# Taking ten of 1,591 edge-tile gathers from GpSimd's queue and giving their rows to SyncE

## The chip, the cores and the metric

One Trainium2 chip, one of its eight cores. The metric is the device time of one execution in microseconds, as the median over several runs. Queues are named after the engine that issues them: POOL is GpSimd, SP is SyncE, DVE is VectorE, ACT is ScalarE, PE is TensorE, PEld its weight loads. A "q" behind a name (SPq, DVEq) is that engine's sequencer: register work, semaphores and the issuing of DMAs.

## The reference, cut to what matters

12,500 nodes with 256 features and 212,500 edges (200,000 random ones and one loop per node), sorted by destination. Each node is normalised; then three parts are added up:

```python
msg = XW[src] * norm[:, None]
z_local = jax.ops.segment_sum(msg, dst, num_segments=n) + b_gcn     # a row per edge, summed by destination
z_global = beta / n * (H @ HtH @ W_V)
x = x + normalize(relu(z_local + z_global)) + linear_attention(xn)
x = x + shared_mlp(layernorm(x)) + gated_experts(layernorm(x))      # 4 experts, top 2
```

The change touches only the fetching of rows for `z_local`: for each edge the row of its source node, 256 values.

## The kernel before, in words

**Table.** The first stage writes `table` to memory: for each node its scaled row, split into three bfloat16 parts of 256 columns that add up to the float32 value, so 768 values or 1,536 bytes per node.

**Edges.** 128 edges are an edge tile; `K` = 7 tiles are a group (896 edges whose destinations lie in a window of `W` = 64 nodes). There are 238 groups; the first `NS` = 10 take another way, the other 228 are gathered: 227 of seven tiles and a last one of two, 1,591 tiles. The source indices lie in SBUF, `sidx`, one column per tile.

**Gather.** `pool_group` (L293 to L305) runs on POOL, one indirect DMA per tile (L303): each fetches 128 rows into one of 14 slots of `G`, seven for even groups and seven for odd ones. POOL's program is unrolled over all 228 groups. Before tile 0 of group g it waits until PE has used the first four tiles of group g-2 (semaphore `half`), and before tile 4 until PE is through with that group (`agg`).

**Aggregation.** `pe_group` (L314 to L328) waits for the group's gathers, for its one-hot matrices `oh` (DVE, L309) and for the bank, and then does 42 small matmuls (L322): 7 tiles, 3 parts, 2 halves of the features, each with the gathered rows as weights and the one-hot matrix as moving data. DVE then adds the result into the window of `zT` (L337), after a register load of the window's place (L287).

**Pairs.** The last stage handles 98 node tiles in `NP` = 49 pairs. Step j runs part b of pair j (the MLP: lines L783 to L953) interleaved with part a of pair j+1 (local and global products, normalisation, lines L655 to L769), and the transposes of pair j+2 (L628). Groups of edges stand at fixed places in a step ("a", "b", "c", "d"): three of `PAT` = (3, 3, 3, 2, 3, 3, 3, 2) groups per step over eight steps (`RUN`), five times over (`NPB`), 40 pairs with 110 groups (`BG` = 22 each time), then seven pairs with `END` = (3, 3, 3, 3, 4, 4, 3) groups and two with none. Groups 95 to 204 lie in the 40 pairs, 205 to 227 in the end. On SP, PE, ACT and DVE the middle of this is a hardware loop.

**SP in the pairs.** `sp_a` (L604 to L613) loads the two node tiles of pair j+2, once `y` of pair j is complete (DVE, L712); ACT scales them (L619). `sp_b_out` (L955 to L960) stores the two tiles of pair j-1 once DVE has added them up (`oo`, L953). Each is two DMAs of 128 rows. SP executes its program in order. The buffer `wkv` (8 KB per partition) holds weights of an earlier stage and isn't used by the pairs.

Of the kernel before, what the change touches and what calls it, by code (L numbers as in the profile page):

```python
# [22 lines left out]
N, E = 12500, 212500  # L23
# [61 lines left out]
LANDS = 3  # L85
HALF = 4


# [22 lines left out]
def build(nc, x, src_t, dst_t, dst_rows, w_kvT, w_q, w_oT, w_V, w_gcn, b_gcn, b_out, sW1, eW1, sW2, eW2,  # L111
# [7 lines left out]
    with ctx:  # L119
# [132 lines left out]
        M0 = mp[:, 0, 480:484].rearrange("p (h a) -> p h a", h=2)  # L252
        M1 = mp[:, 0, 484:492].rearrange("p (h a) -> p h a", h=2)
        bns = wg[:, :, :].rearrange("p c n -> p (c n)")[:, 0:(NCH - NCA) * CH * 6].rearrange("p (n v) -> p n v", v=6)
        pb = [ctx.enter_context(nc.psum_tensor(f"bank{i}", [P, 512], F32)) for i in range(8)]
# [21 lines left out]
        for stashed, loose in (("s_src", "g_idx"), ("s_raw", "g_gat"), ("s_ohT", "g_e"), ("s_lk", "g_sum"), ("s_c", "g_ch"),  # L277
                               ("s_oh", "g_copy"), ("s_agg", "g_ztr"), ("s_acc", "g_zcp")):
            S[stashed] = S[loose]
# [13 lines left out]
        def pool_group(pool, g, k=K):  # L293

            s = g % 2
            wait(pool, S["half"], g - 1)
            stand(pool)
            for j in range(k):
                if j == HALF:
                    wait(pool, S["agg"], g - 1)  # L300
                    stand(pool)
                n = (g + NS) * K + j
                pool.indirect_dma_start(G[:, s * K + j, :], None, table,  # L303
                                        bass.IndirectOffsetOnAxis(ap=sidx[:, n:n + 1], axis=0)
                                        ).then_inc(S[f"gat{s}"], 16)  # L305
# [7 lines left out]

        def pe_group(pe, g, it, s, k=K):  # L314
            pe.wait_ge(S[f"gat{s}"], it * (16 * K) + 16 * k)
            pe.wait_ge(S["oh"], g + 1)
            wait(pe, S["acc"], g - 1)
            for j in range(k):
                for part in range(3):
                    for c in range(2):  # L320
                        o_ = part * D + c * P
                        last = nc.tensor.matmul(AGG[s][:, c, :], G[:, s * K + j, o_:o_ + P], oh[:, s, j, :],  # L322
                                                start=(j == 0 and part == 0 and c == 0),
# [625 lines left out]
        def dve_b_out(dve, j, it, s):  # L949
            wait(dve, S[f"st{s}"], it * 32)  # L950
            for t in range(2):
                dve.wait_ge(S["pout"], 2 * j + 2)
                nc.vector.tensor_tensor(oo[:, s, t, :], yy[:, s, t, :], OPS[t], ALU.add).then_inc(S["oo"], 1)  # L953

        def sp_b_out(sp, j, s, last=False):  # L955
            for t in range(2):
# [76 lines left out]
        def groups_of(b, r):  # L1033

            first = GQ1 - NS + sum(PAT[:r])
            return [(b * BG + g, b * (BG // 2) + g // 2, g % 2) for g in range(first, first + PAT[r])]

        def groups_of_end(n):
# [3 lines left out]
            first = GQ1 - NS + NPB * BG + sum(END[:n])  # L1042
            return [(g, g // 2, g % 2) for g in range(first, first + END[n])]

# [42 lines left out]
        def _(sp):  # L1087
# [65 lines left out]
            def fast():  # L1153
# [26 lines left out]
                sp_a(sp, 1, 1)  # L1180
                sp_a(sp, 2, 0)
                sp_a(sp, 3, 1)
                sp_b_out(sp, 0, 0)
                with sp.Fori(1, NP // 2 - 1) as it:
                    for s in range(2):
                        sp_a(sp, it * 2 + (s + 2), s)
                        sp_b_out(sp, it * 2 + (s - 1), 1 - s)
                for j in range(NP - 3, NP):
                    pairs_end(j)
                sp_b_out(sp, NP - 1, (NP - 1) % 2, True)  # L1190
# [751 lines left out]
        def _(pe):  # L1942
# [107 lines left out]
            def pair(j, it, s, groups):  # L2050
# [3 lines left out]
                def group(place):  # L2054
                    if place in at_:
                        g, turn, slot = at_[place]
                        pe_group(pe, g, turn, slot, size_of(g))

# [129 lines left out]
```

## Time and profile before

| | us |
|---|---|
| median of 3 runs | 2276.59 (2274.48 to 2277.54) |
| profiled execution, its own time | 2269.17 |
| span of the profiled execution, first to last instruction | 2266.1 |
| PE busy | 1888.7 (83%) |
| POOL busy | 1618.2 (71%) |
| DVE busy | 1386.6 (61%) |
| ACT busy | 958.8 (42%) |

The profiled execution is 7.4 us (0.33%) below the median of the runs; 3.1 us of it lie outside the span. Register work, semaphores and the issuing of DMAs are not counted as busy, so SP has no row there. An "issue" wait is time in which an engine waited for nothing that the profile shows. Times in the views count from the start of the span.

### The profile page before, as it was taken

What the parts mean: (1) busy time and instruction counts of PE and PEld (TensorE: products, weight loads), DVE (VectorE), ACT (ScalarE), POOL (GpSimd) and SP (SyncE); (2) the same over time, 40 slices, a digit from 0 to 9 for tenths busy, and PEclk for the clock granted to TensorE, in tenths of its full rate; (3) what the DMA queues carried; (4) which work ended last, traced back from release to release, by engine and by line L of the source; (5) the groups of instructions that cost most, each with busy time, mean ns of one, the idle gap of its engine ahead of it and who ended that gap; (6) DMA issues with size and microseconds to landing.
All of it is one profiled execution on the core that took longest, in us unless ns stands there. A gap on an engine that the chain in (4) does not pass through costs nothing.

```text
span 2266.1 us, 51654 instructions
## 1 busy us (share of the span) xinstructions
PE 1888.7 (83%) x16790; PEld 1361.2 (60%) x16790; DVE 1386.6 (61%) x4849; ACT 958.8 (42%) x2528; POOL 1618.2 (71%) x1694
## 2 busy tenths in 40 slices
PE   4008988998888998858999898898989999998787
PEld 4005665666566666546667666676767666676555
DVE  9796555665556555435666666666666666665554
ACT  8774444444444444313334344434434443443323
POOL 7747777777777777777777777777777777777760
PEclk9999999999999999978999999999999999999989
DMA  9896666666666666655666666666566666666650
GB/s 332 282 364 210 197 175 192 198 193 197 178 190 197 194 186 171 192 168 162 180 172 178 181 175 176 173 181 178 171 181 173 176 181 174 178 174 176 177 159 15
DMA packets 186393, 425.34 MB, mean 188 GB/s; under 512 B 36323, under 2 KB 102926, under 8 KB 186110
## 3 DMA queue, kind: packets, MB, share of 16 engines
q0 software_dynamic: 107072, 331.26, 51.2%
q1 hardware_dynamic: 79038, 90.56, 12.1%
q8 instruction: 147, 2.41, 0.4%
q14 instruction: 136, 1.11, 0.2%
HBM read 380.41 MB, written 41.28 MB: 186 GB/s over the span
## 4 chain that ended last, share of the span: by engine, by line
POOL 41%; issue 23%; PE 21%; DMA 6%; DVE 5%; SPq 1%; ACT 1%; DVEq 0%; POOLq 0%; ACTq 0%
POOL G L303 41%; PE bank L481 4%; DMA G<-table,sidx 3%; PE bank L322 3%; PE bank L794 3%; DMA table<-G 2%; PE bank L662 2%; PE bank L945 1%; SPq L1096 1%; PE bank L527 1%; PE bank L417 1%; PE bank L655 1%; DMA zT<-in_x 1%; PE bank L913 1%; PE bank L942 1%
## 5 line engine op out<-in xcount | busy, mean ns | idle before, releaser
L303 POOL DMA_INDIRECT G<-table,sidx x1591 | 1514.6, 952 | 542.9 <-issue 524.1
L322 PE MATMUL bank<-oh,G 128*128 128x64 bf16 x9546 | 339.7, 198 | 192.3 <-DMA G<-table,sidx 187.4
L322 PEld LDWEIGHTS bank<-oh,G 128*128 128x128 bf16 x9546 | 320.9, 101 | 239.1 <-DMA G<-table,sidx 123.7
L481 PE MATMUL bank<-wkv,arena 128*128 128x512 f32 x784 | 366.5, 612 | 0.0
L794 PE MATMUL bank<-arena,w 128*128 128x256 f32 x1176 | 285.2, 394 | 0.0
L794 PEld LDWEIGHTS bank<-arena,w 128*128 128x128 f32 x1176 | 227.1, 197 | 56.1 <-issue 24.2
L481 PEld LDWEIGHTS bank<-wkv,arena 128*128 128x128 f32 x784 | 148.6, 200 | 148.7 <-issue 148.7
L803 ACT ACTIVATE arena<-bank,hb 128x256 f32<-128x256 f32 x294 | 122.9, 469 | 248.5 <-PE bank L794 248.4
L507 DVE TENSOR_REDUCE arena<-arena 128x16 f32<-128x1024 f32 x98 | 119.4, 1219 | 160.2 <-ACT arena L492 159.5
L662 PE MATMUL bank<-mp,arena 128*128 128x512 f32 x392 | 186.7, 599 | 0.0
L309 DVE TENSOR_TENSOR oh<-dloc,bank 128x448 bf16<-128x448 f32 (+1 forms) x228 | 139.9, 613 | 6.0 <-issue 5.9
L337 DVE TENSOR_TENSOR zT<-zT,bank 128x128 f32 x228 | 65.3, 286 | 108.6 <-PE bank L322 73.1
L527 PEld LDWEIGHTS bank<-arena 128*128 128x128 f32 x784 | 101.3, 192 | 38.7 <-issue 36.8
L489 ACT ACTIVATE arena<-bank 128x512 f32<-128x512 f32 x98 | 58.5, 597 | 148.4 <-PE bank L481 148.4
L433 DVE SCALAR_TENSOR_TENSOR arena<-arena 128x8 f32<-128x8 f32 (+2 forms) x199 | 33.0, 166 | 134.1 <-ACT arena L740 66.5
L945 PE MATMUL bank<-w,arena 128*128 128x256 f32 x392 | 113.4, 413 | 0.0
L655 PE MATMUL bank<-wg,arena 128*128 128x256 f32 x392 | 107.8, 398 | 3.9 <-issue 3.9
L346 POOL DMA_INDIRECT w<-in_x,sidx x70 | 86.2, 1231 | 33.2 <-issue 17.3
L527 PE MATMUL bank<-arena 128*128 128x128 f32 x784 | 104.8, 277 | 1.8 <-DVE arena L517 1.8
L811 DVE TENSOR_TENSOR arena<-bank,gbB 128x8 f32<-128x8 f32 x49 | 8.2, 167 | 155.8 <-PE bank L783 155.8
L492 ACT ACTIVATE arena<-bank 128x512 f32<-128x512 f32 x98 | 58.5, 597 | 105.3 <-PE bank L481 105.3
L662 PEld LDWEIGHTS bank<-mp,arena 128*128 128x128 f32 x392 | 72.2, 194 | 51.0 <-issue 48.2
(263 smaller groups left out, 3023.2 us busy)
## 6 DMA issues: line engine op xcount, KB each, us to landing
G<-table,sidx POOLq DMA_INDIRECT x1591
arena<-in_x SPq DMA_DIRECT2D x194, 128.0 KB
table<-G SPq DMA_DIRECT2D x49, 384.0 KB, 5.1
out_rows<-arena SPq DMA_DIRECT2D x97, 128.0 KB
zT<-in_x SPq DMA_DIRECT2D x13, 896.0 KB, 14.4
arena<-stash SPq DMA_DIRECT2D x10, 896.0 KB, 5.9
stash<-w POOLq DMA_DIRECT2D x23, 384.0 KB, 5.6
arena<-srow SPq DMA_DIRECT2D x10, 448.0 KB, 4.8
```

Of the source, the lines that this page charges most:

```text
L303: pool.indirect_dma_start(G[:, s * K + j, :], None, table, bass.IndirectOffsetOnAxis(ap=sidx[:, n:n + 1], axis=0)).then_inc(S[f"gat{s}"], 16)
L309: nc.vector.tensor_tensor(oh[:, s, 0:k, :], dloc[:, ds((g + NS) * K, k)].unsqueeze(2).to_broadcast([P, k, W]), COLS[s].unsqueeze(1).to_bro ...
L322: last = nc.tensor.matmul(AGG[s][:, c, :], G[:, s * K + j, o_:o_ + P], oh[:, s, j, :], start=(j == 0 and part == 0 and c == 0), stop=(j == ...
L346: pool.indirect_dma_start(land[:, slot, j, :], None, x, bass.IndirectOffsetOnAxis(ap=sidx[:, t + j:t + j + 1], axis=0)).then_inc(S[f"sg{sl ...
L481: last = nc.tensor.matmul(pb[bank][:, :], ttk[:, s, c, :], wkv[:, c, half * INNER:(half + 1) * INNER], start=(c == 0), stop=(c == 1))
L507: nc.vector.tensor_reduce(msum, sq, AX, ALU.add).then_inc(ch, 1)
L527: last = nc.tensor.matmul(pb[4][:, h * P:h * P + P], vs[:, s, h * P:h * P + P], ks[:, s, h * P:h * P + P], start=False, stop=False, skip_g ...
L655: nc.tensor.matmul(pb[2][:, t * D:t * D + D], ag[:, t, c * P:c * P + P], wg[:, c, :], start=(c == 0), stop=(c == 1))
L662: last = nc.tensor.matmul(pb[3 + t][:, :], ttf[:, t, c * P:c * P + P], mp[:, c, :], start=(c == 0), stop=(c == 1))
L794: last = nc.tensor.matmul(H1PS[m], w1[:, c, m, :], uT[:, c, :], start=(c == 0), stop=(c == 1))
L803: nc.scalar.activation(h1[:, m, :], H1PS[m], ACT.Relu, bias=hb[:, m:m + 1]).then_inc(S["h1e"], 1)
L945: last = nc.tensor.matmul(OPS[t], h2[:, 1 + r, o_:o_ + P], w3[:, 1 + r, :], start=False, stop=(r == 1))
```

## The change

Ten of the 1,591 tiles are no longer gathered by POOL. They are the last tiles (j = 6) of ten groups: in each of the five rounds of eight pairs the first group of pair 5, and the first group of pair 1 of the round after it (the last of these in the END pairs). POOL's program skips them, and the counts that PE waits for are lowered to match (`gathers_to`).

SP fetches their rows instead. Once, ahead of the pairs, ten small DMAs bring the ten index columns into partition 0, as rows of `row_i` (in the second part of `wkv`). Then in each of the 40 pairs, after `sp_a` and `sp_b_out`, `sp_rows` fetches 32 rows (a quarter of a tile): four times it loads eight indices into registers and issues eight DMAs of one row each, 1,536 bytes to one partition of `rowed`, two slots in the first part of `wkv`. Four pairs fill a slot. Rows of pairs 0 to 3 of a round are used in pair 5, those of pairs 4 to 7 in pair 1 of the next round. PE's groups in question read their last tile from there, after one more wait (`rowg0`, `rowg1`). Before the first row of a slot SP waits until PE has used the slot's last contents. SP's loop over two pairs becomes a loop over eight.

```diff
--- before.py
+++ after.py
@@ -84,6 +84,11 @@
 SCHUNKS = [(t, min(SCH, NSE - t)) for t in range(0, NSE, SCH)]
 LANDS = 3
 HALF = 4
+RT = 2 * NPB
+RR = P // (RUN // 2)
+RB = 8
+ROWED = {GQ1 - NS + b * BG + sum(PAT[:RUN // 2 + 1]): 2 * b for b in range(NPB)}
+ROWED.update({GQ1 - NS + b * BG + PAT[0]: 2 * b - 1 for b in range(1, NPB + 1)})
 
 
 def limits_hold():
@@ -251,6 +256,9 @@
         r0, r1, T1 = (mp[:, 0, 470 + 2 * k:472 + 2 * k] for k in range(3))
         M0 = mp[:, 0, 480:484].rearrange("p (h a) -> p h a", h=2)
         M1 = mp[:, 0, 484:492].rearrange("p (h a) -> p h a", h=2)
+        wflat = wkv[:, :, :].rearrange("p c n -> p (c n)")
+        rowed = [wflat[:, n * 3 * D // 2:(n + 1) * 3 * D // 2].bitcast(BF16) for n in range(2)]
+        row_i = wflat[0:1, 3 * D:3 * D + RT * P].bitcast(I32)
         bns = wg[:, :, :].rearrange("p c n -> p (c n)")[:, 0:(NCH - NCA) * CH * 6].rearrange("p (n v) -> p n v", v=6)
         pb = [ctx.enter_context(nc.psum_tensor(f"bank{i}", [P, 512], F32)) for i in range(8)]
 
@@ -275,7 +283,7 @@
 
             "g_idx g_gat g_e g_ch g_sum g_copy g_sc g_zero g_clear g_ztr g_zld g_zcp g_oh g_ab g_dps").split()}
         for stashed, loose in (("s_src", "g_idx"), ("s_raw", "g_gat"), ("s_ohT", "g_e"), ("s_lk", "g_sum"), ("s_c", "g_ch"),
-                               ("s_oh", "g_copy"), ("s_agg", "g_ztr"), ("s_acc", "g_zcp")):
+                               ("s_oh", "g_copy"), ("rowi", "g_sc"), ("rowg0", "g_clear"), ("rowg1", "g_zld"), ("s_agg", "g_ztr"), ("s_acc", "g_zcp")):
             S[stashed] = S[loose]
 
         def stand(e):
@@ -299,6 +307,8 @@
                 if j == HALF:
                     wait(pool, S["agg"], g - 1)
                     stand(pool)
+                if g in ROWED and j == K - 1:
+                    continue
                 n = (g + NS) * K + j
                 pool.indirect_dma_start(G[:, s * K + j, :], None, table,
                                         bass.IndirectOffsetOnAxis(ap=sidx[:, n:n + 1], axis=0)
@@ -311,15 +321,18 @@
                                     COLS[s].unsqueeze(1).to_broadcast([P, k, W]),
                                     ALU.is_equal).then_inc(S["oh"], 1)
 
-        def pe_group(pe, g, it, s, k=K):
-            pe.wait_ge(S[f"gat{s}"], it * (16 * K) + 16 * k)
+        def pe_group(pe, g, it, s, k=K, m=None, gathers=None):
+            pe.wait_ge(S[f"gat{s}"], it * (16 * K) + 16 * k if gathers is None else gathers)
             pe.wait_ge(S["oh"], g + 1)
             wait(pe, S["acc"], g - 1)
+            if m is not None:
+                pe.wait_ge(S[f"rowg{m[1]}"], m[0] * (16 * P) + 16 * P)
             for j in range(k):
+                of = G[:, s * K + j, :] if m is None or j < K - 1 else rowed[m[1]]
                 for part in range(3):
                     for c in range(2):
                         o_ = part * D + c * P
-                        last = nc.tensor.matmul(AGG[s][:, c, :], G[:, s * K + j, o_:o_ + P], oh[:, s, j, :],
+                        last = nc.tensor.matmul(AGG[s][:, c, :], of[:, o_:o_ + P], oh[:, s, j, :],
                                                 start=(j == 0 and part == 0 and c == 0),
                                                 stop=(j == k - 1 and part == 2 and c == 1),
                                                 skip_group_check=True)
@@ -952,6 +965,26 @@
                 dve.wait_ge(S["pout"], 2 * j + 2)
                 nc.vector.tensor_tensor(oo[:, s, t, :], yy[:, s, t, :], OPS[t], ALU.add).then_inc(S["oo"], 1)
 
+        def sp_row_indices(sp):
+            for g, m in ROWED.items():
+                n = (g + NS) * K + K - 1
+                sp.dma_start(row_i[:, m * P:(m + 1) * P], src_t[:, n:n + 1].rearrange("p o -> o p"),
+                             allow_slow_non_contiguous=True).then_inc(S["rowi"], 16)
+            sp.wait_ge(S["rowi"], 16 * RT)
+
+        def sp_rows(sp, b, r):
+
+            m, slot, at_ = b * 2 + r // (RUN // 2), r // (RUN // 2), r % (RUN // 2) * RR
+            if at_ == 0 and not constant(b, 0):
+                earlier = (b - 1) * BG + sum(PAT[:RUN // 2 + 1]) if slot == 0 else b * BG + PAT[0]
+                sp.wait_ge(S["agg"], earlier + (GQ1 - NS + 1))
+            for q_ in range(at_, at_ + RR, RB):
+                nodes = nc.values_load_multi_w_load_instructions(
+                    row_i[0:1, ds(m * P + q_, RB)], [mybir.EngineType.SP], min_val=0, max_val=N - 1,
+                    skip_runtime_bounds_check_because="sources are nodes, and the table holds them all")[1]
+                for k, n in enumerate(nodes):
+                    sp.dma_start(rowed[slot][q_ + k:q_ + k + 1, :], table[ds(n, 1), :]).then_inc(S[f"rowg{slot}"], 16)
+
         def sp_b_out(sp, j, s, last=False):
             for t in range(2):
                 sp.wait_ge(S["oo"], 2 * j + t + 1)
@@ -1033,14 +1066,32 @@
         def groups_of(b, r):
 
             first = GQ1 - NS + sum(PAT[:r])
-            return [(b * BG + g, b * (BG // 2) + g // 2, g % 2) for g in range(first, first + PAT[r])]
+            return [(b * BG + g, b * (BG // 2) + g // 2, g % 2, rows_of(b, r) if g == first else None,
+                     gathers_to(b, r, g)) for g in range(first, first + PAT[r])]
+
+        def rows_of(b, r):
+
+            if r == RUN // 2 + 1:
+                return b, 0
+            if r == 1 and not constant(b, 0):
+                return b - 1, 1
+            return None
+
+        def gathers_to(b, r, g):
+
+            each, so_far = BG // 2 * K, g // 2 * K + size_of(g if constant(b, 0) else b * BG + g)
+            for at_, run in ((GQ1 - NS + sum(PAT[:RUN // 2 + 1]), 0), (GQ1 - NS + PAT[0], 1)):
+                if g % 2 == at_ % 2 and not (run and constant(b, 0)):
+                    each, so_far = each - 1, so_far - (g >= at_ and (run or not constant(b, NPB))) + run
+            return b * (16 * each) + 16 * so_far
 
         def groups_of_end(n):
 
             if n >= len(END):
                 return []
             first = GQ1 - NS + NPB * BG + sum(END[:n])
-            return [(g, g // 2, g % 2) for g in range(first, first + END[n])]
+            return [(g, g // 2, g % 2, rows_of(NPB, n) if g == first and n == 1 else None,
+                     gathers_to(NPB, n, g - NPB * BG) ) for g in range(first, first + END[n])]
 
         def places(groups):
 
@@ -1178,15 +1229,23 @@
                 sp.wait_ge(S["hth"], NT)
                 sp_a(sp, 0, 0)
                 sp_a(sp, 1, 1)
-                sp_a(sp, 2, 0)
-                sp_a(sp, 3, 1)
-                sp_b_out(sp, 0, 0)
-                with sp.Fori(1, NP // 2 - 1) as it:
-                    for s in range(2):
-                        sp_a(sp, it * 2 + (s + 2), s)
-                        sp_b_out(sp, it * 2 + (s - 1), 1 - s)
-                for j in range(NP - 3, NP):
-                    pairs_end(j)
+                sp_row_indices(sp)
+
+                def pair(j, s, b, r):
+                    if not constant(j, NP - 2) and not constant(j, NP - 1):
+                        sp_a(sp, j + 2, s, constant(j, NP - 3))
+                    if not constant(j, 0):
+                        sp_b_out(sp, j - 1, 1 - s)
+                    if not constant(b, NPB):
+                        sp_rows(sp, b, r)
+
+                for r in range(RUN):
+                    pair(r, r % 2, 0, r)
+                with sp.Fori(1, NPB) as b:
+                    for r in range(RUN):
+                        pair(b * RUN + r, r % 2, b, r)
+                for j in range(NPB * RUN, NP):
+                    pair(j, j % 2, NPB, j - NPB * RUN)
                 sp_b_out(sp, NP - 1, (NP - 1) % 2, True)
 
             def general():
@@ -2053,8 +2112,8 @@
 
                 def group(place):
                     if place in at_:
-                        g, turn, slot = at_[place]
-                        pe_group(pe, g, turn, slot, size_of(g))
+                        g, turn, slot, m, gathers = at_[place]
+                        pe_group(pe, g, turn, slot, size_of(g), m, gathers)
 
                 if more:
                     pe_a_local(pe, j + 1, 0)
```

## Rows read from the trace of the kernel before

**Rows 1.** The page: busy time, and the chain by engine.

```profile
PE 1888.7 (83%) x16790; PEld 1361.2 (60%) x16790; DVE 1386.6 (61%) x4849; ACT 958.8 (42%) x2528; POOL 1618.2 (71%) x1694
...
POOL 41%; issue 23%; PE 21%; DMA 6%; DVE 5%; SPq 1%; ACT 1%; DVEq 0%; POOLq 0%; ACTq 0%
```

**Rows 2.** Two stretches: length, busy PE, PEld, DVE, ACT, POOL (instructions), clock, DMA share, GB/s.

```profile
1040.00:2030.00 990.00, 914.13 (x8115) 672.74 (x8116) 638.35 (x2544) 400.03 (x1121) 737.99 (x775) 0.98 0.62 177
2030.00:2206.00 176.00, 143.98 (x1329) 105.95 (x1328) 96.72 (x386) 58.66 (x168) 129.40 (x137) 0.93 0.60 172
```

**Rows 3.** Line L303 on POOL, in the 40 pairs; durations in ns.

```profile
L303 POOL DMA_INDIRECT G<-table,sidx x775: 940/946/1215, 1040.0 to 2029.6; - x194
...
  issue: 241.8, 746
  PE bank L322: 10.5, 29
```

**Rows 4.** Waits in the 40 pairs: total us, times, longest.

```profile
PE bank L322 <- DMA G<-table,sidx: 62.7, 44, 5.4
```

**Rows 5.** Timeline of POOL: start, duration, instruction, idle before it.

```profile
1556.43 0.95 POOL L303 DMA_INDIRECT G<-table,sidx  x1 [0.30 <-issue]
1557.68 0.95 POOL L303 DMA_INDIRECT G<-table,sidx  x1 [0.30 <-issue]
```

**Rows 6.** Timeline of PE at the same place.

```profile
1559.70 1.39 PE L322 MATMUL bank<-oh,G 128*128 128x64 bf16 x42 [2.10 <-DMA G<-table,sidx]
```

**Rows 7.** Timeline of POOL, one long gap.

```profile
1605.14 0.94 POOL L303 DMA_INDIRECT G<-table,sidx  x1 [2.65 <-issue]
```

**Rows 8.** Timeline of PE near the end.

```profile
2205.24 1.40 PE L322 MATMUL bank<-oh,G 128*128 128x64 bf16 x42 [1.93 <-DMA G<-table,sidx]
```

**Rows 9.** Timeline of SP's DMA issues, one pair and a half.

```profile
1519.98 0.98 SPq L612 DMA_DIRECT2D arena<-in_x  x2
1525.76 1.05 SPq L960 DMA_DIRECT2D out_rows<-arena  x2
1542.87 0.98 SPq L612 DMA_DIRECT2D arena<-in_x  x2
```

**Rows 10.** Line L612 on SP, in the 40 pairs; durations in ns.

```profile
L612 SPq DMA_DIRECT2D arena<-in_x x80: 332/355/1049, 1052.1 to 2012.2; - x80
L612 SPq FUSED_REGOPS  x78: 60/60/66, 1075.0 to 2012.1; - x78
L612 SPq MOVE arena<-in_x x78: 29/29/29, 1075.1 to 2012.2; - x78
```

**Rows 11.** Line L960 on SP, in the 40 pairs.

```profile
L960 SPq DMA_DIRECT2D out_rows<-arena x80: 344/355/1450, 1057.4 to 2018.1; - x80
```

**Rows 12.** Line L1092: constants, the first of them a single row of 952 bytes.

```profile
L1092 SPq DMA_DIRECT2D wkv<-in_c_limit x1: 329/329/329, 1.7 to 1.7; - x1
...
L1092 SPq DMA_DIRECT2D rank<-in_c_rank x1: 432/432/432, 2.9 to 2.9; - x1
```

**Rows 13.** Line L287: register loads of one word from SBUF, DVE.

```profile
L287 DVEq TENSOR_LOAD <-base_i x238: 297/305/334, 184.3 to 2215.9; - x119
L287 DVEq FUSED_REGOPS  x142: 46/46/71, 331.1 to 2013.7; - x142
```

**Rows 14.** Line L1055: SP's one register load.

```profile
L1055 SPq TENSOR_LOAD <-flag_i x1: 469/469/469, 167.5 to 167.5; - x1
```

**Rows 15.** Timeline of ACT: scaling of the tiles that SP loaded.

```profile
1529.92 1.09 ACT L619 ACTIVATE arena<-arena,cb,c 128x256 f32<-128x256 f32 x2
```

**Rows 16.** Timeline of SP just ahead of the pairs.

```profile
959.50 1.77 SPq L612 DMA_DIRECT2D arena<-in_x  x4
```

**Rows 17.** Timeline of SP, its next issue.

```profile
1009.38 0.80 SPq L612 DMA_DIRECT2D arena<-in_x  x2
```

**Rows 18.** The DMA queues in the 40 pairs.

```profile
q0 software_dynamic: 49556, 152.26, 54.9%
```

**Rows 19.** Line L1123: a small strided load, partition by partition.

```profile
L1123 SPq DMA_DIRECT2D gw<-in_gW x1: 2062/2062/2062, 54.0 to 54.0; - x1
```

## The prediction

> **What bounds the kernel now.** I read the page first: PE is busy 83% of the span and POOL 71%, yet the chain that ended last lies on POOL for 41% and on "issue" for 23% [rows 1]. So the busy share misleads. The table by stretch shows the 40 pairs, where the change acts: of 990 us PE is busy 914 and POOL 738 [rows 2]. POOL's line tells why 738 is a full queue: 775 gathers, 0.946 us each, before 746 of them a gap put down to "issue" (241.8 us in all), and only 29 waits for PE, together 10.5 us [rows 3]. 738.0 + 241.8 + 10.5 is the whole 990 us: POOL never rests. The timeline has the pitch, 1.25 us from one gather to the next (1556.43 to 1557.68), of which 0.30 us is a fixed gap [rows 5]; now and then a gap is 2.65 us [rows 7]. From the other side: PE waits 44 times for gathered rows, 62.7 us in all [rows 4]. One such wait: the gather issued at 1556.43 is the last of its group, ends at 1557.38, and PE starts at 1559.70, 2.3 us after it, having waited 2.10 [rows 5, 6]. POOL's queue sets the pace, PE has 62.7 / 40 = 1.6 us of air per pair. At the end it is the same: before PE's last seven-tile group at 2205.24 stands a wait of 1.93 us for the gather [rows 8].
>
> The pitch of the pairs: stores run from 1057.4 to 2018.1 over 39 pitches, the last being the second of its two [rows 11], 0.7 us after the first [rows 9]: (2018.1 - 1057.4 - 0.7) / 39 = 24.62 us per pair.
>
> **What POOL gains.** Ten gathers go: 10 x 1.25 = 12.5 us [rows 5]. With the mean of the stretch, 990.3 / 775 = 1.278, it would be 12.8 [rows 3]. I take 12.5. Does it reach the end? It is lost only where POOL would have waited for PE anyhow, and those 29 waits have a mean of 10.5 / 29 = 0.36 us, hardly more than the fixed 0.30 gap. A skipped tile puts POOL 1.25 us ahead once in four pairs, and PE waits 6.3 us for gathers in four pairs, so PE moves up with it. The last skipped tile is in pair 41, and PE still waits for POOL after it [rows 8]. All 12.5 us count, if SP delivers. The pitch would be 24.62 - 12.5 / 40 = 24.3 us.
>
> **What SP takes on.** This is what decides. Now SP issues four DMAs per pair. Two loads take 0.98 us from the start of the first to the end of the second, two stores 1.05 [rows 9]. A DMA holds the sequencer 0.355 us, with 0.060 of address arithmetic and 0.029 for a MOVE before it [rows 10, 11]. 0.98 - 2 x 0.355 = 0.27 lies between two loads; the same stands ahead of the first, so a load pair costs 1.25, a store pair 1.05 + 0.34 = 1.39, together 2.6 us.
>
> A row: its DMA has one descriptor instead of 128. The only single row in the trace took 0.329 us, against 0.355 for 128 rows, and a broadcast nearby 0.432 [rows 10, 12]. So the duration hardly depends on the size. I take 0.355, with arithmetic and MOVE of 0.089, and of the 0.27 between two DMAs I leave off 0.06 for the semaphore that a row doesn't wait for: 0.355 + 0.21 = 0.565 us. Bounds: 0.355 + 0.089 = 0.444 below, 0.355 + 0.27 = 0.625 above. Times 32: 18.1 us (14.2 to 20.0).
>
> Four register loads per pair, of eight neighbouring words each. The trace has only loads of one word: 0.305 us on DVE, 0.469 for the one on SP [rows 13, 14]. What eight cost no row shows. Lower bound: one trip for all eight, 0.4 with 0.1 for the address (0.046 and its gaps), 1.6 us per pair. Upper bound: a trip for each word. A bare register instruction takes 0.046 [rows 13], so of 0.305 some 0.26 is the trip: 0.305 + 7 x 0.26 = 2.1, with the address 2.2, 8.9 us per pair. I take the lower kind, 0.5 with the SP row's weight, 2.0 us per pair: it is one instruction, and the words lie side by side.
>
> SP per pair: 2.6 + 18.1 + 2.0 = 22.7 us, under 24.3, with 1.6 to spare. But nearly full. It tips when a load with its address exceeds (24.3 - 20.7) / 4 = 0.9 us, that is when each further word costs over 0.07.
>
> **What is queued behind the rows.** After a store at 1526.8 SP has had nothing to do until 1542.6 [rows 9]. Now 20.1 us of rows begin there and end at 1546.9, so the next `sp_a` issues 4.3 us late. Who waits: ACT scales those tiles at 1529.92 in a step in which SP had issued them by 1520.96 [rows 9, 15]. The rows of a gather need 2.3 us to land; taking that for the load, 1529.9 - 1521.0 - 2.3 leaves 6.6 us. 4.3 fit. The store behind it was due at 1548.5 and meets its time. If the cover were gone, each late us would be PE's as well, since the transposes wait for ACT.
>
> **The rest, at no time.** The index columns: ten small strided DMAs, 0.4 to 2.06 us each [rows 12, 19], at most 21 us, in a stretch in which SP is idle from 961.3 to 1009.4 [rows 16, 17]; uncovered, up to 21. PE's extra waits: slot 0 is full by the end of pair 3 and used in pair 5, slot 1 is full by the end of pair 7 and used two pairs later, a whole pair of margin at 22.7 us per pair. SP's own waits for the slots: the slot's last use was three pairs and more ago. The loop of eight pairs has fewer ends than that of two. DMA engines: a gathered row costs 54.9% x 16 x 990 / (775 x 128) = 0.088 us of an engine [rows 3, 18]. The rows move from one queue to another; should all of SP's fall on one engine, that adds 32 x 0.088 = 2.8 us per 24.3, 12% on engines busy 62% [rows 2]. It isn't full.
>
> **Sum.** 2269.2 - 12.5 = 2256.7 for the profiled execution. The runs' median lies 7.4 above it; taken along, 2276.6 - 12.5 = 2264.1.
>
> **The rivals.**
>
> (A) Each word of a register load pays its own trip. Then SP, not POOL, paces the pairs, and the saving is void: the pitch is SP's. Place: the four loads ahead of each eight rows. Price: (SP's time - 24.62) x 40, less the 6 us of air once. With full trips SP needs 2.6 + 18.1 + 8.9 = 29.6: 5.0 x 40 - 6 = +193, 2470. With half a trip per further word (0.305 + 7 x 0.13 = 1.2, with the address 1.3, 5.3 per pair) it needs 26.0: 1.4 x 40 - 6 = +49, 2326. For it: the load of one word is nearly all trip, and SP's took 0.469. Against: one instruction. It decides from 0.9 us per load on.
> The Trainium skill speaks for this rival. Runtime: NRT & Kernel Launch, Instruction fetch mechanics, says that a register load costs about 0.2 us per register even in bulk. As an estimate by that page, eight registers are 1.6 us, 1.7 with the address, SP needs 27.5 per pair, and the time is about 2385. The trace agrees with it for one word (0.305) and is silent on eight.
>
> (B) Rows are issued more slowly than a lone DMA: with the 0.432 of the broadcast instead of 0.355, a row is 0.64, SP needs 20.5 + 2.0 + 2.6 = 25.1: 0.5 x 40 - 6 = +13, 2290. With the upper bound 0.625 it is 24.6, the old pitch: no change. For it: SP's issues took up to 1.049 and 1.450 us in single cases [rows 10, 11]. Against: the medians are both 0.355.
>
> (C) SP keeps up, but POOL's lead is eaten by PE: the 29 waits become longer, or rows land so late that PE waits. Half of the 12.5 lost is 2270, all of it 2277. Against: PE's 62.7 us of waiting.
>
> **How the numbers follow.** SP keeps up and nearly all is gained: 0.47, 2264, its own range 2258 to 2271. (A) 0.35, of it 0.22 up to 2400. (B) 0.10, half of it no change. (C) 0.08, most of it within the bound. A change of 0.2%, 4.5 us, is what a measurement here tells from none. Faster: 0.47. Same: 0.05 from (B) and 0.07 from (C), 0.12. Slower: 0.35 + 0.05 + 0.01 = 0.41. The sides are near each other because one unmeasured price, eight words in one load, lies on either side of its tipping point; 2264 is the likeliest single case. The range goes from 2258 to 2430: it takes in (B), (C) and (A) up to 1.9 us per load with its address, and leaves out about 0.13 above and 0.05 below.
>
> **What would show it in the profile after.** Right: nine gathers fewer in the 40 pairs, at the same 1.25 pitch, the "issue" gaps unchanged, PE's waits for gathers still there; SP's row DMAs at a pitch near 0.565, a register load at about 0.4 to 0.5; a gap of one or two us before `sp_a` or the stores in each pair; stores at a pitch of 24.3. Wrong by (A): register loads of 1 us and more, SP without a gap, ACT's scaling (L619) waiting for the loads, POOL waiting for PE and PE for ACT. Wrong by (B): the same, with row DMAs over 0.40. Wrong by (C): POOL's waits for PE near 20 us instead of 10.5. Wrong altogether would be a PE group that waits for `rowg`.

## The result, and the profile after

The changed kernel takes 2257.31 us (median of 4, 2256.35 to 2258.69) against 2277.07 for the kernel before in the same session (4 runs, 2274.48 to 2278.24): ratio 0.9917, 95% interval 0.9901 to 0.9933, 19.8 us or 0.83% faster. Profiled execution against profiled execution the difference is smaller: 2269.17 to 2256.35, 12.8 us. The forecast was 2264, with 2258 as the lower end of its range: the median lies 0.7 us below that end.

The page of the changed kernel: busy time, the chain, and two lines on the gathers (count, busy us and mean ns, idle time before them by what ended it) and on SP's single rows. They answer to [rows 1].

```profile
PE 1880.9 (83%) x16790; PEld 1354.0 (60%) x16790; DVE 1385.0 (61%) x4849; ACT 958.9 (43%) x2528; POOL 1613.9 (72%) x1684
...
POOL 36%; PE 24%; issue 22%; DMA 7%; DVE 6%; ACT 2%; SPq 1%; DVEq 1%; POOLq 0%; ACTq 0%
...
L313 POOL DMA_INDIRECT G<-table,sidx x1581 | 1508.5, 954 | 529.0 <-issue 503.6
...
wkv<-table SPq DMA_DIRECT2D x1280, 1.5 KB
```

The chain still lies on POOL and its gaps. The gathers after, 1040 to 2030 us, as in [rows 3] (line L313 now):

```profile
L313 POOL DMA_INDIRECT G<-table,sidx x776: 942/949/1218, 1039.9 to 2028.8; - x194
...
  issue: 234.3, 740
  PE bank L335: 15.7, 36
```

And PE's wait for gathered rows in that stretch, to be set against [rows 4]:

```profile
PE bank L335 <- DMA G<-table,sidx: 55.3, 43, 5.3
```

POOL is full as before (740.1 busy, 234.3 + 15.7 idle). PE still waits for it 43 times; POOL waits for PE 15.7 us instead of 10.5. No PE group waits for `rowg`.

SP after, by line: the register loads of eight words, the single rows, the index columns, the stores.

```profile
L982 SPq TENSOR_LOAD <-wkv x160: 684/696/1239, 1011.9 to 1998.9; - x160
L982 SPq FUSED_REGOPS  x128: 46/51/80, 1232.2 to 1998.8; - x128
```

```profile
L986 SPq FUSED_REGOPS  x1280: 37/37/47, 1012.7 to 2002.6; - x183
L986 SPq MOVE wkv<-table x1280: 29/29/39, 1012.8 to 2002.6; - x183
L986 SPq DMA_DIRECT2D wkv<-table x1280: 224/225/323, 1012.9 to 2002.7; - x183
```

```profile
L971 SPq DMA_DIRECT2D wkv<-in_src_t x10: 512/597/662, 965.1 to 971.2; - x10
...
DMA to landing us min/median/max: 4.5/4.8/5.1
```

```profile
L993 SPq DMA_DIRECT2D out_rows<-arena x98: 332/356/933, 1059.1 to 2250.8; - x98
```

SP's timeline in one pair and a half (start, length from the first issue to the end of the last), to be set beside [rows 9], and SP's waits from 1300 to 1900:

```profile
1502.76 15.96 SPq L986 DMA_DIRECT2D wkv<-table  x32
1519.09 1.29 SPq L625 DMA_DIRECT2D arena<-in_x  x2
1522.70 0.96 SPq L993 DMA_DIRECT2D out_rows<-arena  x2
1525.11 15.96 SPq L986 DMA_DIRECT2D wkv<-table  x32
1541.45 1.00 SPq L625 DMA_DIRECT2D arena<-in_x  x2
```

```profile
SPq L291 <- DVE arena L966: 81.2, 22, 5.4
SPq L291 <- DVE arena L725: 14.5, 6, 3.5
```

The 32 rows take 15.96 us, three of the four loads lying among them. The trace's single issues have a row at a pitch of 0.41 us, so a load with all that is slower around it costs (15.96 - 32 x 0.41) / 3 = 0.95. That is an upper reading: the single records have 1.22 us (median) from one row to the next across a load, which is 0.81 more than without one; the rest of the 0.95 is a few slower rows at the start. SP is idle 95.7 / 600 x 24.3 = 3.9 us of each pair, and stores come at 24.3 us per pair (2006.39 against 1059.06 for the first, 39 pitches).

### The profile page after: what moved, and what is told of

It reads as the page before. It is cut to its first block, busy times and chain, and to the rows that moved or that the text cites. A ratio compares the mean times of both kernels' runs of the same rounds, so it can differ in the third digit from the quotient of the medians.

```text
span 2254.1 us, 55593 instructions
## 1 busy us (share of the span) xinstructions
PE 1880.9 (83%) x16790; PEld 1354.0 (60%) x16790; DVE 1385.0 (61%) x4849; ACT 958.9 (43%) x2528; POOL 1613.9 (72%) x1684
## 3 DMA queue, kind: packets, MB, share of 16 engines
q1 hardware_dynamic: 83038, 92.54, 12.5%
## 4 chain that ended last, share of the span: by engine, by line
POOL 36%; PE 24%; issue 22%; DMA 7%; DVE 6%; ACT 2%; SPq 1%; DVEq 1%; POOLq 0%; ACTq 0%
POOL G L313 36%; PE bank L494 4%; PE bank L807 4%; DMA G<-table,sidx 4%; PE bank L335 4%; PE bank L675 2%; DMA table<-G 2%; SPq L1147 1%; PE bank L540 1%; PE bank L958 1%; PE bank L926 1%; PE bank L430 1%; PE bank L796 1%; PE bank L668 1%; DMA zT<-in_x 1%
## 5 line engine op out<-in xcount | busy, mean ns | idle before, releaser
L313 POOL DMA_INDIRECT G<-table,sidx x1581 | 1508.5, 954 | 529.0 <-issue 503.6
L335 PE MATMUL bank<-oh,G 128*128 128x64 bf16 x9486 | 334.8, 197 | 186.1 <-DMA G<-table,sidx 179.9
```

Source lines behind the costliest of these rows:

```text
L313: pool.indirect_dma_start(G[:, s * K + j, :], None, table, bass.IndirectOffsetOnAxis(ap=sidx[:, n:n + 1], axis=0)).then_inc(S[f"gat{s}"], 16)
L335: last = nc.tensor.matmul(AGG[s][:, c, :], of[:, o_:o_ + P], oh[:, s, j, :], start=(j == 0 and part == 0 and c == 0), stop=(j == k - 1 and ...
```

## The experiments

Ratios are to the kernel before, run on the same chip in the same session, its medians there being 2275.96 us (e1 to e4), 2275.95 (e5 to e8), 2272.07 (e9, e10) and 2273.13 (e11, e12). Amounts in us are differences of medians, which can lie 1 or 2 us beside the ratio. e1 to e4 take the change apart, e5, e6 and e12 the register loads, e7 to e11 POOL's queue.

**e1, e4: both kernels once more,** without an edit.

> The kernel before, unchanged, beside its own runs. Theory P (POOL's queue sets the pace and the ten skipped gathers are the whole gain): its profile has the 1.25 us pitch of the first one, and its time is that of the kernel before within 0.2%. Its other use: the runs of before stood 5 to 9 us above its profiled execution (2269.2), those of the changed kernel only 0 to 2 us above its own (2256.4). If the 7 us too much in the measured gain (20 instead of 12.8) are chance of the execution, this profile lies anywhere from 2267 to 2279, and shows where the time is.

> The changed kernel, unchanged, on the chip on which the others run. Theory P: 12.5 us under the kernel before, ratio 0.9945. Rival R (something beside POOL's queue gains too, such as fewer transfers of GpSimd's kind at once): again near 20 us, ratio 0.991.

Measured: before 1.0004 (0.9994 to 1.0015), so the comparison is good to 0.1%; after 2255.95 us, 0.9912 (0.9895 to 0.9928). The surplus over 12.5 us is real: even at the upper end of the interval the gain is 16 us.

**e2: POOL's half alone.** POOL skips the ten tiles, SP fetches nothing, PE reads the neighbouring slot and doesn't wait for rows, so ten tiles of edges are left out of the sums.

```diff
-                    if not constant(b, NPB):
-                        sp_rows(sp, b, r)
...
-            if m is not None:
-                pe.wait_ge(S[f"rowg{m[1]}"], m[0] * (16 * P) + 16 * P)
...
-                of = G[:, s * K + j, :] if m is None or j < K - 1 else rowed[m[1]]
+                of = G[:, s * K + (j if m is None else min(j, K - 2)), :]
```

> POOL skips the ten tiles and nobody fetches them: SP issues no row, PE uses the tile before in their place (so ten tiles of edges are left out of the sums, and the tiles next to them are counted with the wrong edges). Theory P: SP's rows are wholly hidden, so the time is that of the changed kernel within 0.1%. Rival S (SP's rows cost something, by late loads or by sharing the DMA engines): faster than the changed kernel by over 3 us.

Measured: 2255.38, 0.9903 (0.9887 to 0.9920). Without 1,280 DMAs and 160 register loads the time is that of e4 within 0.6 us, less than the scatter: with POOL's ten gathers gone, SP's work is hidden.

**e3: SP's half alone.** SP fetches the rows, PE waits for them, but POOL gathers all tiles and PE uses those.

```diff
-                if g in ROWED and j == K - 1:
-                    continue
...
-            pe.wait_ge(S[f"gat{s}"], it * (16 * K) + 16 * k if gathers is None else gathers)
+            pe.wait_ge(S[f"gat{s}"], it * (16 * K) + 16 * k)
...
-                of = G[:, s * K + j, :] if m is None or j < K - 1 else rowed[m[1]]
+                of = G[:, s * K + j, :]
```

> SP fetches all 1,280 rows, PE waits for them, but POOL gathers all tiles as before and PE uses POOL's. Theory P: the time of the kernel before within 0.1%. Rival R, if the gain came from SP's side (its new order, its loop of eight pairs): faster than before. Rival S: slower than before by over 3 us.

Measured: 2279.29, 1.0014 (1.0005 to 1.0023). SP's half gives nothing by itself; the surplus lies on POOL's side. It even costs 1 to 5 us here, a little more than the 0.1% that was expected, and which wait it lengthens was not looked into.

**e5, e6, e12: one, two and sixteen words per register load** instead of eight (32, 16 and 2 loads per pair), the rest as in the change.

```diff
-RB = 8
+RB = 1
```

> The changed kernel, but each register load brings one index, so 32 loads per pair instead of four. The changed kernel's trace has 0.41 us per row and 0.69 us for a load of eight. Taking 0.30 us for one word and 0.1 for its address, SP needs 2.6 + 32 x (0.41 + 0.40) = 28.5 us per pair, over the 24.3 of the pairs. Rival A of the prediction (SP paces the pairs once it is over) at work: 4.2 x 40 = 168 us slower than the changed kernel, near 2425, with SP never idle and the pairs at 28.5 us. Against it: if SP's lateness were absorbed by the buffers, the time would stay near 2257.

> Two indices per load, 16 loads per pair: 2.6 + 32 x 0.41 + 16 x (0.36 + 0.1) = 23.1 us, under 24.3 by 1.2. If the tipping point lies where SP's sum reaches the pitch of the pairs: the time of the changed kernel within 0.2%. If lateness counts earlier than that, because the loads of x are released in mid-pair: 5 to 20 us slower.

> The kernel after with two register loads of sixteen words per pair in place of four of eight. Loads took 0.43, 0.64 and 0.69 us for one, two and eight words. Theory S (from the second word on a word costs 0.01 us): 0.77 us for sixteen, SP has 4 x 0.8 - 2 x 0.88 = 1.4 us less to do per pair, waits that much longer, and the time is that of the change, ratio 0.992. Rival T (the price goes in steps, a new trip for each eight words): 1.1 us and more; still no change of the time, since SP has some 4 us to spare per pair, but its idle time per pair stays as it is.

The register loads of e5, e6 and e12, 1300 to 1900 us (ns: shortest, median, longest):

```profile
L982 SPq TENSOR_LOAD <-wkv x542: 424/431/965, 1300.1 to 1899.8; - x181
```

```profile
L982 SPq TENSOR_LOAD <-wkv x322: 631/637/1484, 1300.6 to 1898.7; - x161
```

```profile
L982 SPq TENSOR_LOAD <-wkv x50: 1131/1229/1851, 1304.7 to 1896.6; - x50
```

Measured: e5 2675.04 us, 1.1747 (1.1726 to 1.1767); e6 2452.98, 1.0777 (1.0759 to 1.0795); e12 2251.74, 0.9901 (0.9886 to 0.9915). A load takes 0.43, 0.64, 0.69 (changed kernel) and 1.23 us for 1, 2, 8 and 16 words. That is neither one trip for all nor a trip for each: the second word costs 0.21, the six after it 0.05 together, the eight after those 0.54. e12 speaks for theory T there. SP's waits grow from 95.7 to 118.4 us in these 600, so its idle time rose 0.9 us per pair, between the two theories. The time stays, as both had it.

I had e5 and e6 wrong. e5 was to take 2425 us with 0.30 for a load; a row and its load take 0.99 us there, 32 of them 31.6. e6, with 0.36 us for two words, was to cost nothing. At 0.64, two rows and their load take 1.62 us, 16 of them 26, with the four other DMAs 28.6, over the 24.3 that SP has. So what rival (A) of the prediction said would follow, SP pacing the pairs, is real; its cause, a trip for each of the eight words, is not. The stores come at 35.2 us per pair in e5 and 29.6 in e6, each 1.0 above the sum of SP's terms (34.2 and 28.6). What an SP that is too slow looks like, 1300 to 1900 us, in e5 and then in e6 (waiter, what it waits for, us, times, longest):

```profile
ACT arena L632 <- DMA arena<-in_x: 216.5, 22, 14.6
POOL G L313 <- PE bank L335: 196.6, 43, 14.4
DVE arena L883 <- ACT arena L872: 190.0, 17, 12.9
```

```profile
ACT arena L632 <- DMA arena<-in_x: 140.1, 30, 11.0
POOL G L313 <- PE bank L335: 127.3, 50, 8.3
DVE arena L883 <- ACT arena L872: 109.7, 20, 9.2
```

SP has no waits at all there. ACT waits for its late tiles, and POOL for PE. The clock is lower too: PE is busy 419 of 600 us in e5 with a mean granted clock of 0.84 of the full 2.4 GHz, against 0.98 in [rows 2].

**e7, e8, e9: how much a skipped tile gives.** All without SP's rows. e7 skips tile 6 of all 110 groups of the pairs, e8 the last two tiles of the ten groups, e9 one tile of ten neighbouring groups, 210 to 219. The edits of POOL's side (PE's counts and slots follow):

```diff
# e7
-                if g in ROWED and j == K - 1:
+                if GQ1 - NS <= g < GQ1 - NS + NPB * BG and j == K - 1:
# e8
+                if g in ROWED and j >= K - 2:
# e9
+                if g in CLOSE and j == K - 1:     # range(210, 220)
```

> POOL skips the last tile of all 110 groups of the 40 pairs, SP fetches none, PE uses the neighbour tile instead (so 110 tiles of edges are left out of the sums). POOL would need 24.3 x 40 less 100 x 1.25 = 125 us less than in the changed kernel, 21.2 us per pair. PE's own pace: it waits 1.6 us per pair for gathers before the change, so 24.6 - 1.6 = 23.0. Theory: PE takes over at 23.0 us per pair, and the gain over before is 62 to 70 us, not 137: near 2210. Rival: PE's other waits shrink too, and the gain comes near 137, 2140.

> POOL skips the last two tiles of the ten groups, SP fetches none, PE uses a neighbour tile instead (20 tiles of edges are left out). Theory P: twice the gain of ten, 25 us under before by POOL's pitch, and 12.5 us under the changed kernel. If ten really gain 20: 40 under before. If PE already eats part of the lead: less than 10 under the changed kernel.

> POOL skips the last tile of ten groups that stand together, 210 to 219, in the END pairs; nobody fetches the rows, PE uses the tile before in their place (ten tiles of edges left out), and SP's small work stays away. In the profiles so far POOL's queue stands still for some 2.6 us once in 16 groups (96, 112, 128 and so on). With the ten skips of the change, one or two in each 16 groups, these gaps came one or two gathers later and were 1.4 or 0.6 us long instead of 2.6. Theory G (each skip pays twice, its own 1.25 us and up to 1.25 us of the gap that follows it, so the place of the skips matters): here nine of the ten skips fall between the gaps at 208 and 224, so only the one at 224 goes; the gain over before is 12.5 + 2.4 = 15 us, about 2261. Rival H (ten gathers fewer gain 20 us wherever they are): 2256.

Measured: e7 2192.36, 0.9635 (0.9619 to 0.9651), 83.6 us less; e8 2234.62, 0.9814 (0.9793 to 0.9835), 41 us less, twice the gain of ten; e9 2256.21, 0.9936 (0.9922 to 0.9950), 15.9 us less by the medians and 14.5 by the ratio, its interval reaching from 11 to 18. e7's gain was expected at 62 to 70 us and is larger; what made PE's pace better than expected was not followed. e9 has nine of its skips between two long gaps: 10 x 1.25 and one gap of 2.65 - 0.30 make 14.9, theory G's number, and rival H's 20 lies outside the interval. The margin is thin: e9's absolute time is the 2256 of rival H, since the kernel before ran faster in that session too, and by the stores of one profile each (the table below) e9 gains 17 to 19. Its trace says more than its time: the gap ahead of tile 1 of group 208 is whole, and where that of group 224 stood the usual 0.30 is left:

```profile
2038.12 0.94 POOL L314 DMA_INDIRECT G<-table,sidx  x1 [2.62 <-issue]
```

```profile
2166.34 0.94 POOL L314 DMA_INDIRECT G<-table,sidx  x1 [0.30 <-issue]
```

The gain per tile is 2.0 us for ten and twenty spread tiles, 1.5 to 1.6 for ten close ones, and 0.76 for 110, where PE has become the bound. e7's stretch from 1100 to 1900 (length; busy PE, PEld, DVE, ACT, POOL with instructions; clock, DMA share, GB/s), and POOL's wait for PE in it:

```profile
1100.00:1900.00 800.00, 779.81 (x7038) 572.71 (x7036) 551.83 (x2222) 351.38 (x980) 546.92 (x577) 1.00 0.59 167
```

```profile
POOL G L313 <- PE bank L334: 98.2, 68, 5.5
```

**e10, e11: POOL's long gaps.** A tile takes POOL 1.25 us; where do the other 0.75 of its gain come from? POOL's timeline has one gap of 2.65 where others have 0.30 [rows 7]. The single records show such a gap once in 16 groups, ahead of tile 1 of groups 16, 32, 48 and so on to 224, in the kernel before and in e1, e3 and e10; it measures 2.6 in most places and up to 4.3 (e1, group 112). In the kernels with ten or twenty spread skips it comes a tile or two later from the first skip on, and is shorter in most places. The changed kernel ahead of group 160 (tile 2), and ahead of group 224 (tile 2), against the same place in [rows 7]:

```profile
1598.36 0.95 POOL L313 DMA_INDIRECT G<-table,sidx  x1 [0.30 <-issue]
1601.38 0.95 POOL L313 DMA_INDIRECT G<-table,sidx  x1 [2.08 <-issue]
```

```profile
2162.09 0.94 POOL L313 DMA_INDIRECT G<-table,sidx  x1 [0.30 <-issue]
2164.40 0.95 POOL L313 DMA_INDIRECT G<-table,sidx  x1 [1.36 <-issue]
```

Of the blocks of 16 groups with two skips, the gap measures 0.64 us once and is gone once. e10 asks whether the gap hangs on a place in POOL's program: twelve idle semaphore increments ahead of the first gather. e11 turns the change's sign: the ten tiles are gathered once more.

```diff
# e10
             def fast():
+                for _ in range(12):
+                    stand(pool)
                 table_written()
# e11
+                if g in MORE and j == K - 1:      # 109, 120, 131, ... 208
+                    if MORE[g]:
+                        pool.wait_ge(S["g_clear"], 16 * MORE[g])
+                    pool.indirect_dma_start(spare, None, table,
+                                            bass.IndirectOffsetOnAxis(ap=sidx[:, n:n + 1], axis=0)
+                                            ).then_inc(S["g_clear"], 16)
```

> The kernel before with twelve idle semaphore increments on POOL ahead of its first table gather, at a place where POOL waits for the table anyway; every instruction behind them stands twelve places later in POOL's program. If the gaps come from the place in the program (fetching of instructions), they come earlier, by one group and some tiles or so, and may be of another length: the gap at 16n, tile 1, is gone from there. If they come from the number of gathers or from a place in the data, they stay at 16n, tile 1. The time: that of before within 0.2% if their length stays; up to 20 us less if they shrink.

> The kernel before, and POOL gathers the last tile of ten groups (109, 120, 131 and so on to 208, the ten of the change) a second time, into a buffer that nobody reads; nothing is left out. It is the change's gain with its sign turned. Theory G (a gather costs its own 1.25 us; what the skipping gave beyond 12.5 us were POOL's long gaps, which got shorter by as much): each added gather costs 1.25 us plus, if the long gap ahead of groups 112, 128 and so on follows the number of gathers ahead of it, another 1.25: between +12.5 us (ratio 1.0055) where the gap doesn't grow past 2.6 us and +25 us (1.011) where it does; in the second case the gaps of 2.6 us stand one tile earlier or measure 3.9 us. Rival H (the surplus was in the runs' scatter and had nothing to do with POOL's queue): +12.5 us, gaps of 2.6 us unchanged in place and length.

Measured: e10 2273.98, 1.0009 (0.9999 to 1.0019), the gaps at tile 1 of the same groups. Twelve places in POOL's program don't move them, which speaks against the place alone as their cause. e11 2268.71, 0.9978 (0.9966 to 0.9989): **ten gathers more, and the kernel is 4.4 us faster.** Neither theory had that. The page's line on the gathers of the kernel before and of e11 (e11 has ten further gathers on a line of their own):

```profile
L303 POOL DMA_INDIRECT G<-table,sidx x1591 | 1514.6, 952 | 542.9 <-issue 524.1
```

```profile
L305 POOL DMA_INDIRECT G<-table,sidx x1591 | 1513.9, 952 | 528.0 <-issue 505.8
```

In e11 no 2.6 us gap is left from group 97 to group 224. One comes back ahead of tile 1 of group 225, after the last added gather. Tile 1 of group 160 in e11, to be set against [rows 7], and tile 1 of group 225:

```profile
1599.51 0.95 POOL L305 DMA_INDIRECT G<-table,sidx  x1 [0.30 <-issue]
```

```profile
2183.16 0.94 POOL L305 DMA_INDIRECT G<-table,sidx  x1 [2.79 <-issue]
```

Gaps of POOL over 1 us from 1040 us on, with the time from the first to the last store, each from one profiled execution. These gaps are of two kinds: those for which the profile shows no wait ("issue"), and POOL's waits for PE, given apart in a column of their own:

| kernel | gathers | long gaps: number, sum us | of these for PE | first to last store us |
|---|---|---|---|---|
| before | 1591 | 9, 22.9 | 1, 1.4 | 1206.3 |
| e1 (before again) | 1591 | 11, 28.3 | 3, 3.3 | 1210.7 |
| e3 (SP's half) | 1591 | 12, 27.6 | 4, 4.6 | 1212.2 |
| e10 (increments) | 1591 | 11, 29.0 | 3, 5.0 | 1212.8 |
| e11 (ten more) | 1601 | 4, 6.9 | 3, 4.1 | 1208.0 |
| after | 1581 | 11, 17.0 | 5, 6.2 | 1191.7 |
| e4 (after again) | 1581 | 9, 15.2 | 3, 4.6 | 1187.1 |
| e2 (POOL's half) | 1581 | 12, 17.4 | 6, 7.4 | 1190.2 |
| e12 (sixteen words) | 1581 | 11, 17.1 | 5, 7.5 | 1188.9 |
| e9 (ten close) | 1581 | 8, 21.5 | 1, 1.0 | 1193.7 |
| e8 (twenty) | 1571 | 7, 8.8 | 6, 7.0 | 1167.5 |

The sums account for the times of all but e11. The four with all gathers average 27.0 us of long gaps and 1210.5 us between the stores. The four with ten fewer average 16.7 and 1189.5: 10.3 us less in gaps with 12.5 of gathers make 22.8, and 21.0 are measured. (The gaps of the "issue" kind fall by 13.2, from 23.4 to 10.2; POOL's waits for PE take 2.9 back.) e8: 25 of gathers and 18.2 of gaps make 43.2, measured 43.0. e9: 12.5 and 5.5 make 18.0, measured 16.8. e11: 12.5 more for gathers and 20.1 less in gaps make 7.6 less, measured 2.5 less; some 5 us of it the gaps don't explain, 2 of which are the usual 0.30 that is left where a long gap is gone.

What the gap is, is only half told. The trace's records of POOL's semaphore waits show its sequencer passing the wait for `agg` 1.92 us after that for `half` in an ordinary group, but 8.4 to 10.6 in groups 16n (10.56 in group 112, 9.27 in group 160), with 5.23 in group 128 as the one exception. So the sequencer stops for up to 8.6 us while it hands out tiles 0 to 3. About 2.3 of it show; the other 6 are covered by gathers handed out before: in group 160 the wait for `half` is passed at 1596.60, and four more gathers start behind that, the last at 1601.55, before the gap ahead of 1605.14. In e11 the interval is 4.35 in group 112 and never over 3.9 from there to group 224. The steps of 16 groups hold for ten and twenty skips. They don't hold for e11's group 225, and not for e7, which after its 110 skips has, from group 97 on, one long gap of the "issue" kind, ahead of tile 2 of group 220:

```profile
2067.47 0.94 POOL L313 DMA_INDIRECT G<-table,sidx  x1 [1.36 <-issue]
```

So the number of the group alone doesn't set the place either. Why the sequencer stops, what sets the place, and whether e11's cure is its additional gather, its further semaphore or its wait, stays open: no run separated them.

## Why the prediction was right, and where it was off

**What bounds the kernel: right.** POOL's queue sets the pace before and after, and its gathers alone move the time (e2, e3).

**POOL's gain, 12.5 us: the mechanism right, the size off.** The step "ten gathers go: 10 x 1.25" measures 20 to 21 us in the medians (e2 20.6, e4 20.0, the first comparison 19.8). The term of 1.25 per gather stands; missing were the 8 to 10 us by which POOL's long gaps shrink. I had one such gap among my rows [rows 7], called it "now and then", and counted the gaps as given. The "issue" gaps did not stay unchanged, as I had written: 524.1 us fell to 503.6 with ten gathers less, where ten usual gaps are 3.0. That the median was 7.4 us above the profiled execution I took along as a constant; the profiled pair differs by 12.8, so the profiled execution of before was a low one (its span is 11.6 below e1's), and the agreement with 12.5 is a coincidence. The missing term is why 2257.31 lies just below the range's lower end of 2258 and not near 2264.

**All of the 12.5 reaches the end: right.** POOL's waits for PE grew by 5.2 us in 990, PE's for POOL fell by 7.4. Rival (C) is out for ten tiles; e7 shows its place, far beyond.

**SP's rows, 0.565 us: too dear.** Measured 0.41, under my lower bound of 0.444. The DMA itself takes 0.225, not the 0.355 of a DMA of 128 rows: my rule that the duration hardly depends on the size failed, as it rested on one lone row [rows 12]. Its arithmetic too was shorter, 0.037 for 0.060. That makes 13.1 us per pair, not 18.1. Rival (B) is out.

**Register loads, 0.5 us: too cheap.** Measured 0.70, and 0.81 to 0.95 with what stands around it, 3.2 to 3.8 us per pair for 2.0. The point from which, at my price for a row, SP would have paced the pairs was 0.9: with 18.1 us for the rows SP would have stood at 23.9 to 24.5, at the very edge. The two errors ran against each other, and that of the rows was the larger; SP is busy 24.3 - 3.9 = 20.4 us per pair, where I had 22.7. That it keeps up was right, but partly by luck: the price of a row, which I had wrong, gave the room that the price of a load took. Of SP's 20.4 the terms give 19.5 (2.6 + 13.1 + 3.8); some 0.3 of the rest is the end of its loop over eight pairs, where it stands 2.5 to 3.1 us, three times in this trace.
The Trainium skill, Runtime: NRT & Kernel Launch, Instruction fetch mechanics, has about 0.2 us per register even in bulk. The trace agrees for the second word (0.21) and not for the six after it (0.05); for eight words an estimate by the page is 1.6 us, the measurement is 0.70, and the measurement decides. One word took 0.305 on DVE and 0.43 on SP, above that page's 0.2, so the prediction's "agrees" was generous.
The Trainium skill, DMA: Bandwidth & Descriptors, Latency and other measured facts, has a floor of about 0.6 us for such a load. One word took 0.43 here on SP and 0.305 on DVE [rows 13], below it.

**`sp_a` 4.3 us late: gone.** Rows ending after 16 us leave SP waiting for DVE before loads and stores; ACT has no wait for SP's tiles in the 40 pairs of the changed kernel. **Index columns:** at most 21 us was said, 6.7 they took, hidden. **Slots and `rowg`:** no wait, as forecast. **Pitch:** 24.3 us, as forecast, but from a start of 24.62 that was a low one: e1 and e10 have 24.76 and 24.78, so about 0.5 us per pair was gained and not 0.31.

## What to carry to other kernels

Where one queue sets the pace, take work out of it even if one gather becomes 128 small DMAs on an engine with room, but price the helper by measuring its own loop: here a row cost less and a load more than the nearest rows said, and the errors partly made up for each other. Don't price a gather that goes by its pitch alone. List the gaps of the pacing queue by place and length first: a gap that recurs at a fixed period is a second term, and it may be worth more than the work moved (e11 did ten gathers more and won 4.4 us). An alteration that adds work where you expect a loss is a cheap test of whether you know the price.

No version beyond the change was run. SP has 3.9 us to spare per pair, as an estimate some seven rows with their loads; loads of sixteen words free 0.9 more. What POOL's long gaps leave to be won after the change, up to 9 us (the six of the "issue" kind, 10.7 us, less six usual ones), was not tried.

## What the runs showed of the hardware

- A register load on SP: 0.43, 0.64, 0.69 and 1.23 us for 1, 2, 8 and 16 neighbouring words (e5, e6, the changed kernel, e12).
- A row of 1,536 bytes issued by SP: 0.225 us in the sequencer, 0.41 from one to the next (the changed kernel); the DMA of 128 rows holds the sequencer 0.355 [rows 10].
- The end of SP's loop over eight pairs: 2.5 to 3.1 us, three times in the changed kernel (2.5 to 2.8 in e5).
- POOL's indirect gathers: 0.95 us with 0.30 between, and once in 16 groups (112 gathers) a gap of 2.6 to 4.3, behind which the sequencer stands still for up to 8.6 us (the kernel before, e1, e3, e10); with ten added gathers with a semaphore of their own eight such gaps in a row are gone (e11).
- Where SP alone slows the loop over pairs and PE is less busy, the granted clock is lower too, 1300 to 1900 us: PE busy 419 us at 0.84 in e5, 494 at 0.90 in e6, against 551 at 0.98 in the kernel before.
